# Five feed-forward batches before the expert tiles and three after, places for all gathered rows, and a rearranged prologue

### What does this kernel compute?

```python
h = layernorm(x)
Q, K, V = (h @ W.T split into 16 heads of 16 for W in (W_Q, W_K, W_V))
x = x + (softmax(causal(Q @ K.T / 4)) @ V) @ W_O.T

h = layernorm(x).reshape(4096, 256)
shared = (silu(h @ shared_gate.T) * (h @ shared_up.T)) @ shared_down.T * sigmoid(h @ shared_gate_w.T)
rw, sel = top_k(softmax(h @ gate_w.T), 2); rw = rw / rw.sum(-1)
g, u = split(h @ w_gate_up[e]); expert_out[e] = (silu(g) * u) @ w_down[e]
out = x + shared + sum over the two chosen e of rw[e] * expert_out[e]
```

### What was edited?

Five batches of the shared network run before the expert tiles (FIRST = 5) and three after. Experts are split four per batch, beside batches 1 to 4. The first expert rows are loaded, transposed and split within the fifth batch. After the tiles, the space of the experts' weights holds places for all 64 gathered row tiles and for the sums of the early batches, so a gather waits only for the gather four tiles earlier. The adds are spread by a table over the steps of the last three batches; rows of the last batch are added before its gated sum, and its result is stored in two halves.

In the prologue VectorE makes the clears of the constant rows and of the values' ones, which GpSimd made after its part of the normalisation. For batch 0, queries are written once they are split, keys are written from ScalarE's queue, and each stack is read back in two halves, with a semaphore each.

```diff
+        def first_stack_out(u):
+            sp.wait_ge(freed["dve"], plan.freed("Q", (0, u))[1])
+            rows = qk_dram[u, 0].rearrange("(hd n) s t -> hd s n t", n=PARTS)
+            for n, part in enumerate(Q_PARTS):
+                sp.dma_start(rows[:, :, n, :], qk_sb[u][:, 0, part].bitcast(f32)).then_inc(stack_out, 16)
+
+        def first_stack_back(u):
+            sp.wait_ge(stack_out, stacks_out(0, u))
+            sp.wait_ge(keys_out[u], 16 * len(K_PARTS))
+            if u == 0:
+                sp.wait_ge(const_rows_out, 32 * UNITS)
+            for first in (0, SLOTS_U // 2):
+                some = slice(first, first + SLOTS_U // 2)
+                for op, dst in enumerate((q_st[u][0], k_st[u][0])):
+                    sp.dma_start(dst[:, some, :].bitcast(f32), qk_dram[u, op][:, some, :]).then_inc(first_in_two[u][first > 0], 16)
...
         for u in range(UNITS):
-            stack_out_of_sbuf(0, u)
-            stack_back(0, u)
+            first_stack_out(u)
+            first_stack_back(u)
...
         layer_norm(0, xb, xn, apply=False)
-        pool.memset(const_rows[:, 0], 0.0).then_inc(rows_made, 1)
-        pool.memset(const_rows[:, 1], 1.0).then_inc(rows_made, 1)
-        for n in range(2):
-            chain.step(pool.memset(v_aug[n][:, :, :, DH:STRIP], 1.0))
         pool.memset(zeros[:, :], 0.0).then_inc(zeros_made, 1)
...
                 act.activation(qk_sb[which[1]][:, 1, 0, :], bank, ACT.Copy).then_inc(hi_done, 1)
+                if which[0] == 0:
+                    act.wait_ge(freed["dve"], plan.freed("K", which)[1])
+                    rows = qk_dram[which[1], 1].rearrange("(hd n) s t -> hd s n t", n=PARTS)
+                    for n, part in enumerate(K_PARTS):
+                        act.dma_start(rows[:, :, n, :], qk_sb[which[1]][:, 1, part].bitcast(f32)).then_inc(keys_out[which[1]], 16)
...
+        dve.memset(const_rows[:, 0], 0.0).then_inc(rows_made, 1)
+        dve.memset(const_rows[:, 1], 1.0).then_inc(rows_made, 1)
+        for n in range(2):
+            dve.memset(v_aug[n][:, :, :, DH:STRIP], 1.0).then_inc(ones_made, 1)
         step("moments_x", 0)
...
-            if n == 0:
+            if b == 0 and n in (0, 5):
+                pe.wait_ge(first_in_two[u][n > 0], 32)
+            if b and n == 0:
                 pe.wait_ge(stack_in[u], stacks_ready(b))
...
-HALF = B // 2
...
-EXPERTS_FROM = [0, 0, 5, 10, 16]
+FIRST = 5
+PARITY = B // 2
+EXPERTS_FROM = [0, 0, 4, 8, 12, 16]
+TILES_BESIDE = {5: (0, 1, 1, 1, 1, 1, 3), 6: (1, 1, 2, 1, 2, 1, 2), 7: (1, 2, 1, 1, 2, 1, 2)}
...
+    spent = ex[:, :, :, :].bitcast(f32).rearrange("p e two n -> p (e two n)")
+    back = spent[:, 0:2 * NT * D].rearrange("p (m c d) -> p m c d", m=NT, c=2)
+    loaded = spent[:, 2 * NT * D:2 * NT * D + (B - 1) * TB * D].rearrange("p (b t d) -> p b t d", b=B - 1, t=TB)
...
-        for start, half in ((0, first_half), (HALF, second_half)):
+        for start, end, half in ((0, FIRST, first_half), (FIRST, B, second_half)):
...
+            if not more:
+                for par in range(2):
+                    sp.wait_ge(scattered[par], SCATTERS * PARITY)
+                for n in range(FOUR):
+                    load_pair(n, n)
             sp.wait_ge(y_done, TB * (b + 1))
             sp.dma_start(item(y1_v, b), x1[:, :, :]).then_inc(x1_left, 16)
...
+                for first in range(0, TB, 2):
+                    sp.wait_ge(y_done, TB * b + first + 2)
+                    sp.dma_start(item(out_v, b)[:, first:first + 2], x1[:, first:first + 2, :]).then_inc(x1_left, 16)
...
         for m in range(NT):
-            pair, r = divmod(m, 2 * TB)
-            n = pair * TB + r if r < TB else (pair + HALF) * TB + r - TB
             if m >= TB:
-                pool.wait_ge(both_added, m - TB + 1)
+                pool.wait_ge(gathered[m % TB], 32 * (m // TB))
             for c in range(2):
-                pool.indirect_dma_start(out=back[:, m % TB, c, :], out_offset=None, in_=yg_rows,
-                                        in_offset=bass.IndirectOffsetOnAxis(ap=slots[:, c, n:n + 1], axis=0)).then_inc(gathered[m % TB], 16)
+                pool.indirect_dma_start(out=back[:, m, c, :], out_offset=None, in_=yg_rows,
+                                        in_offset=bass.IndirectOffsetOnAxis(ap=slots[:, c, m:m + 1], axis=0)).then_inc(gathered[m % TB], 16)
...
             if more:
                 split_xT(b + 1)
+            elif b < FIRST:
+                for par in range(2):
+                    lower_x(par, par)
+            beside(FT)
             dve.wait_ge(x1_in, 16 * (b + 1))
...
+            def add_old(j):
+                for m in tiles_beside(b, j):
+                    old, t = divmod(m, TB)
+                    if t == 0:
+                        dve.wait_ge(y1_in[old], 16)
+                        if old >= 2:
+                            dve.wait_ge(result_out[old % 2], 16 * (old // 2))
+                    add_first(m)
+                    add_second(m)
+
+                if j == FT and not more:
+                    dve.wait_ge(x1_in, 16 * B)
+                    for m in range(NT - TB, NT):
+                        add_first(m)
+                    for m in range(NT - TB, NT):
+                        add_second(m)
+                    dve.wait_ge(both_added, NT)
 
             shared(b, more, add_old)
-            dve.wait_ge(y_done, TB * (b + 1))
-            m = (b - HALF) * 2 * TB + TB
-            for t in range(TB):
-                add_first(m + t, t, b * TB + t, x1)
-            for t in range(TB):
-                add_second(m + t, t, b * TB + t, x1)
```

More of the change, by code:

```diff
@@ L257, in build_attention @@
     w_hi_made, w_lo_made = sem("w_hi_made"), sem("w_lo_made")
+    ones_made = sem("ones_made")
     zeros_made, rows_made, const_rows_out = sem("zeros_made"), sem("rows_made"), sem("const_rows_out")
@@ L265, in build_attention @@
     hi_done = sem("hi_done")
-    stack_out = sem("stack_out")
+    stack_out, keys_out = sem("stack_out"), [sem(f"keys_out{u}") for u in range(UNITS)]
     stack_in = [sem(f"stack_in{u}") for u in range(UNITS)]
+    first_in_two = [[sem(f"first_in{u}{n}") for n in range(2)] for u in range(UNITS)]
     max_row_in = [sem(f"max_row_in{u}") for u in range(UNITS)]
@@ L287, in stacks_ready, with stacks_out @@
     def stacks_ready(b):
-        return 16 * READS_U * (b + 1)
+        return 16 * READS_U * b
+    def stacks_out(b, u):
+        first = 16 * len(Q_PARTS)
+        return first * (u + 1) if b == 0 else first * UNITS + 16 * WRITES_U * (UNITS * (b - 1) + u + 1)
     def rows_ready(b):
@@ L305, in _ @@
     def _(sp):
+        def first_stack_out(u):
[12 more added lines that the diff above has]
+                    sp.dma_start(dst[:, some, :].bitcast(f32), qk_dram[u, op][:, some, :]).then_inc(first_in_two[u][first > 0], 16)
         def stack_out_of_sbuf(b, u):
             sp.wait_ge(freed["dve"], plan.freed("K", (b, u))[1])
-            if b:
+            if b >= 2:
                 sp.wait_ge(stack_in[u], stacks_ready(b - 1))
@@ L315, in stack_back @@
         def stack_back(b, u):
-            sp.wait_ge(stack_out, 16 * WRITES_U * (UNITS * b + u + 1))
+            sp.wait_ge(stack_out, stacks_out(b, u))
             if b == 0 and u == 0:
@@ L339, in shared_weights @@
                 sp.wait_ge(scores_ready, GROUPS * PAIRS * UNITS * (B - 1))
-                sp.wait_ge(stack_out, 16 * WRITES_U * UNITS * B)
+                sp.wait_ge(stack_out, stacks_out(B - 1, UNITS - 1))
             if n >= 2:
@@ L521, in step @@
                 if which[0]:
-                    act.wait_ge(stack_out, 16 * WRITES_U * (UNITS * (which[0] - 1) + which[1] + 1))
+                    act.wait_ge(stack_out, stacks_out(which[0] - 1, which[1]))
+                    act.wait_ge(keys_out[which[1]], 16 * len(K_PARTS))
                 act.activation(qk_sb[which[1]][:, 0, 0, :], bank, ACT.Copy, scale=SCALE).then_inc(hi_done, 1)
@@ L799, in _ @@
         pe.wait_ge(pool_chain, 7)
+        pe.wait_ge(ones_made, 2)
         pe.wait_ge(w_lo_made, 2 * DK * UNITS)
@@ L829, with tiles_beside @@
 SLOTS = MOE_TILES * P
-HALF = B // 2
-PER = E // HALF
-assert PER % 2 == 0 and PER == TB
-EXPERTS_FROM = [0, 0, 5, 10, 16]
+FIRST = 5
+PARITY = B // 2
+EXPERTS_FROM = [0, 0, 4, 8, 12, 16]
+TILES_BESIDE = {5: (0, 1, 1, 1, 1, 1, 3), 6: (1, 1, 2, 1, 2, 1, 2), 7: (1, 2, 1, 1, 2, 1, 2)}
+assert sum(sum(v) for v in TILES_BESIDE.values()) == NT - TB
+def tiles_beside(b, j):
+    counts = [n for batch in range(FIRST, B) for n in TILES_BESIDE[batch]]
+    first = sum(counts[:7 * (b - FIRST) + j])
+    return range(first, first + TILES_BESIDE[b][j])
 def ffn_views(stacks, projected, w_lo):
@@ L883, in build_ffn @@
     srow = sb("srow", [P, 2, TB, D])
-    back = srow[:, :, :, :].rearrange("p a (t c) d -> p (a t) c d", c=2)
+    spent = ex[:, :, :, :].bitcast(f32).rearrange("p e two n -> p (e two n)")
+    back = spent[:, 0:2 * NT * D].rearrange("p (m c d) -> p m c d", m=NT, c=2)
```

(101 more changed lines are left out.)

### What did one profiled run look like?

How to read it: one execution, slowest core, us unless ns; L and a number is a source line. 1 busy time by engine, 2 the same in 40 slices (tenths; PEclk the granted TensorE clock), 3 DMA queues, 4 the chain that set the end, 5 groups by cost and what they waited for, 6 DMA issues and landing times. The chain is left out here.

```text
span 922.8 us, 16352 instructions
## 1 busy us (share of the span) xinstructions
PE 776.3 (84%) x5617; PEld 588.1 (64%) x5619; DVE 524.6 (57%) x1158; ACT 402.6 (44%) x777; POOL 356.7 (39%) x658
## 2 busy tenths in 40 slices
PE   2587999999999999998775969849799999897794
PEld 2354665666656565665444857638799999686684
DVE  6374686776767687676414844505344445374553
ACT  3143566565655656564442323404256556222320
POOL 3214265372827356252732176453000000543642
PEclk9798899999999999999886988958799999998997
DMA  5677185656738374661304073725455553552632
GB/s 137 234 290 253 70 299 178 231 187 223 255 130 292 133 270 142 218 197 65 91 1 149 29 239 137 253 105 196 135 184 182 163 172 127 163 172 92 205 99 85
DMA packets 99316, 156.52 MB, mean 170 GB/s; under 512 B 7600, under 2 KB 75184, under 8 KB 95024
## 3 DMA queue, kind: packets, MB, share of 16 engines
q1 hardware_dynamic: 93104, 138.84, 45.0%
q0 software_dynamic: 6144, 16.79, 5.5%
HBM read 85.08 MB, written 70.25 MB: 168 GB/s over the span
## 5 line engine op out<-in xcount | busy, mean ns | idle before, releaser
L609 DVE TENSOR_REDUCE neg_max<-ps_w 128x1 f32<-128x512 f32 (+3 forms) x352 | 200.9, 631 | 71.3 <-PE ps_w L711 71.2
L546 ACT ACTIVATE probs<-ps_w 128x512 f32<-128x512 f32 x320 | 167.7, 610 | 36.5 <-PE ps_w L724 35.4
L1067 POOL DMA_INDIRECT srow<-yg_dram,slots x64 | 63.9, 999 | 195.5 <-DMA yg_dram<-y 140.4
L408 POOL TENSOR_TENSOR pool_scratch<-minus_half 1x1 f32<-1x1 f32 x190 | 34.8, 183 | 264.7 <-ACT probs L546 225.3
L1084 ACT ACTIVATE silu<-ps_f 128x512 f32<-128x512 f32 (+1 forms) x48 | 28.6, 596 | 172.0 <-PE ps_f L193 127.0
L1053 POOL DMA_INDIRECT xg_dram<-srow,slots x64 | 65.7, 1027 | 81.5 <-DMA srow<-xn_dram 35.7
L438 POOL TENSOR_SCALAR_AFFINE_SELECT probs<-probs 128x256 f32<-128x256 f32 (+1 forms) x224 | 93.7, 429 | 0.0
L191 PE MATMUL ps_f<-stacks 128*128 128x512 f32 x176 | 75.5, 429 | 15.7 <-DVE xT_lo_f L1236 7.0
L735 PE MATMUL ps_w<-probs,v_aug 128*32 128x512 f32 (+3 forms) x1024 | 81.7, 462 | 6.1 <-POOL probs L438 5.8
L192 PE MATMUL ps_f<-xT_lo_f,stacks 128*128 128x512 f32 x176 | 73.8, 419 | 0.0
L193 PE MATMUL ps_f<-stacks 128*128 128x512 f32 x176 | 73.4, 417 | 0.0
(11 more groups left out here) (164 smaller groups left out, 1833.9 us busy)
## 6 DMA issues: line engine op xcount, KB each, us to landing
qk_dram<-projected SPq DMA_DIRECT2D x96, 256.0 KB, 4.7
stacks<-qk_dram SPq DMA_DIRECT2D x16, 1024.0 KB, 6.0
xg_dram<-zeros SPq DMA_DIRECT2D x20, 512.0 KB, 10.6
srow<-xg_dram SPq DMA_DIRECT2D x40, 256.0 KB, 2.9
q_st<-qk_dram SPq DMA_DIRECT2D x8, 1024.0 KB, 4.9
k_st<-qk_dram SPq DMA_DIRECT2D x8, 1024.0 KB, 8.5
projected<-experts SPq DMA_DIRECT2D x16, 384.0 KB
yg_dram<-projected SPq DMA_DIRECT2D x20, 256.0 KB, 2.2
```

The source lines that it names most:

```text
L408: ticks = Ticks(pool, pool_ticks, lambda: pool.tensor_tensor(out=pool_scratch[:, 0:1], in0=minus_half[0:1, 0:1], in1=minus_half[0:1, 0:1], ...
L546: act.activation(probs[:, g, p * PAIR + half * BANK:p * PAIR + (half + 1) * BANK], ps_w[:, plan.bank(kind, which, half), :], ACT.Exp).then ...
L609: dve.tensor_reduce(out=neg_max[u][:, qt, first:first + len(heads)], in_=bank[:, 0:len(heads) * width].rearrange("p (h n) -> p h n", h=len ...
L1067: pool.indirect_dma_start(out=back[:, m % TB, c, :], out_offset=None, in_=yg_rows, in_offset=bass.IndirectOffsetOnAxis(ap=slots[:, c, n:n ...
```

### How long did it take before?

| | before |
|---|---|
| median of three runs | 924.4 us (915.44 to 924.53) |
| the profiled execution | 924.51 us |
| its span | 922.8 us |
| TensorE (PE) busy | 776.3 us, 84% |
| VectorE (DVE) busy | 524.6 us, 57% |
| ScalarE (ACT) busy | 402.6 us, 44% |
| GpSimd (POOL) busy | 356.7 us, 39% |

### What did the forecast say?

The prediction took TensorE's empty start and the feed-forward stages around the expert tiles, with TensorE not full, as the bounds; start 8, feed-forward 12 and entry 4 made 24 us off 924.4, about 900 us, range 886 to 914.

### Did it help?

Run time went up by 3.9%.

The changed kernel took 954.67 us (median of 10 runs), the kernel before 921.22 us in the same session: a ratio of 1.0389, with a 95% interval of 1.0349 to 1.0430. It is slower by 3.9%. The profiled execution has a span of 951.3 us against 922.8 us.

A forecast was written before the change was run, and what follows sets the result against it.

The forecast's parts named there:

- The start: Prologue before the feed-forward part: faster normalisations and an earlier reading of the stacks should take 8 us off TensorE's empty start.
- The batch moved ahead: Shared-network batch now run before the expert tiles: it should cost 28 us there.
- The entry to the tiles: Stretch before the expert tiles, 8 us with TensorE busy 2.85: should lose 4 us, loads and transposes running under the batch before.
- The late batches: Shared network after the tiles: three batches left at about 31 us each, as the 3.26 us between batches goes.
- tail: Stretch after the last batch, to the end of the span: 8.4 us before, about 5 us forecast.
- The other side: Late batches: packed gathers disturb TensorE, some 48 us per batch, time near 951 us; slower by over 1% had chance 0.04.

### Why was the prediction wrong?

**What the main cause is.** The time was lost in one batch. The change let GpSimd gather without waiting for VectorE's adds, so that it issued 64 gathers in one unbroken run of 81 us, one every 1.25 us. From about 15 us into that run until 6 us after it the issue of instructions on TensorE and ScalarE was slow: from 820 to 884 us TensorE executed 51 weight loads and matmuls, the matmuls 1.4 to 3.5 us apart, and ScalarE stood idle four times, for 8.5 to 10 us, ahead of operations whose inputs were ready. VectorE was only held up by these two. The first batch after the expert tiles took 101 us, the two after it 27 us each. With only the wait for the adds put back the kernel took 912.87 us, a ratio of 1.0069 to the kernel before in place of 1.0389. The other runs are single ones: without the gathers 876.63 us (0.963); plain copies of the same size to the same places cost nothing with pauses (877.25 us) and showed no slow issue in an unbroken run of 34 us either (884.37 us). A pause after each eight gathers (912.2 us) took TensorE's waits for "issue" in the late batches (idle time for which the profile shows no cause) from 60.3 to 3.4 us. So it is neither the bytes nor the division into five and three batches.

**The start: right, slightly less.** The forecast was 8 us: the normalisations to about 1.7 us without GpSimd's clears beside them, 1.5 us back for VectorE's own clears, and 5 us from the earlier reading of the stacks. The normalisations fell from 6.48 to 1.37 us. The clears held VectorE's first statistics back by 2.3 us (7.29 against 4.96 us). The wait for the stacks fell by 3.3 us (11.15 to 7.83). The first matmul on the stacks came 6.1 us earlier and the feed-forward part began 6.2 us earlier. The Trainium skill, "SBUF — State Buffer", section "Who interferes with whom", says that VectorE in its modes that use two ports and GpSimd exclude each other from a shared port pair. The trace agrees in the times: 6.48 us with GpSimd's clears beside them, 1.37 us with only one clear of 0.30 us left there.

**The batch moved ahead: right.** Forecast 28 us more ahead of the tiles, measured 25.6 us.

**The entry to the tiles: right, somewhat larger.** Forecast 4 us less, measured 8.4 us over the whole stage of the tiles. The entry itself, from the last gated adds to the first matmul with expert weights, went from 6.9 us (652.16 to 659.08) to 1.1 us (671.64 to 672.76), 5.8 us less.

**The late batches: the step that failed.** The prediction put three batches at about 31 us each with a tail of about 5 us, 98 us where 138 had been, "as the 3.26 us between batches goes" (the adds of gathered rows that stood there). In this sum the gathers' effect on the other engines stands at nothing; it appears only in the way to the other side, below. The three batches took 101.1, 27.1 and 26.8 us and the tail 2.6 us, together 157.6 us. Two batches and the tail were better than forecast; the whole miss is the first batch. The wait for the adds, which the change took away, had broken the gathers into runs of at most 21 us, and so limited their effect on TensorE and ScalarE. Without the gathers the one run took 34 us less than the median of the kernel before, against 24 forecast; so the rest of the sum did not promise too much.

**The other side.** The prediction named packed gathers as the strongest way to be slower, with 951 us, and the kernel took 954.67 us. That agreement is partly chance. It expected some 48 us from each of three batches; in fact one batch took 74 us more than the other two, and those lost nothing. A chance of 0.04 was too low. The rows at hand showed TensorE busy for 22.45 of 37 us while GpSimd was scattering, which is the same engine issuing the same kind of transfer, and the change took away the wait that paced it.

### What carries over to other kernels?

A wait that looks like lost time may be what paces a transfer. Before taking it away, look at what the transfer does to the engines beside it: here the waits for "issue" on TensorE while GpSimd scattered or gathered. In this kernel the slow issue showed 11 us or more into a run of gathers, and groups of 10 us with pauses of 2.5 us and more avoided nearly all of it. But with these pauses 64 gathers took about 102 us, and three batches of 27 us are too short to hide that, so the division was worth nothing as it stood. When TensorE and ScalarE slow at once, with "issue" or "remote" as the releaser and the DMA engines half idle, look at what GpSimd issues. And before calling an "issue" gap slow issue, look at what the program makes the operation wait for: here several were plain waits for another engine.

### What was not expected of the hardware?

The slow issue is not a matter of DMA bandwidth. In the slow stretch the DMA engines were busy for 0.43 of the time at 129 GB/s; in the unbroken run of plain copies they were full at 345 GB/s, and TensorE ran at its pace. The Trainium skill, "DMA: Bandwidth & Descriptors", section "Queues, rings and completion order", says that each DMA engine takes turns between the queues that have work for it. Crowded engines alone would have slowed the issue most under the plain copies, and there it was not slowed.

Nor does a late block of instructions explain TensorE's gaps by itself. The Trainium skill, "Runtime: NRT & Kernel Launch", section "Instruction fetch mechanics", says that instructions are fetched by DMA in blocks of 16 KiB, 256 instructions. The page of the profile agrees on the size for one instruction queue (41 packets, 0.67 MB together, 16 KB each); the 27 packets of the other are 8 KB each. But in the changed kernel no packet of either instruction queue begins between 820 and 890 us, and from 820 to 884 us TensorE executed 51 matmuls and weight loads with 1.4 to 3.5 us between the matmuls, rather than stopping once and going on.

What it is in a gather that delays TensorE and ScalarE (its addresses, its descriptors, or GpSimd's work for them) stays open; no run here parts these. The number of packets and the queue do not differ from the plain copies'; GpSimd's pace does: one gather every 1.25 us, one copy every 0.53 us in the unbroken run. It is also open why VectorE was spared.
